# Layer 0's recurrence in three levels of four, its loads requested in the first stage, and the ternary rounding of the L1 matrices on VectorE

## What was changed

The recurrence has three levels: 128 steps are 8 chunks of 4 sub-chunks of 4 steps. The 3 steps inside a sub-chunk run for all 32 sub-chunks, in two halves of 256 columns; three products with A^4 join the ends of the sub-chunks; six carries with A^16 join the chunks; four products correct the ends, and three of 512 columns the rest. Powers made: 2, 3, 4, 8, 12, 16, and the transposes of 2, 4 and 8. AT, A, Cm and D are requested in stage "uin" behind the ternary matrices, the weight sums are spread between its groups, their total and the thresholds move to the start of "scan", the clearing of the slots in device memory moves there too, and the weights and context rows of "x0" are requested there once GpSimd has done nine instructions. GpSimd rounds the three matrices of layer 0; those of layer 1 are rounded by VectorE in four pieces of 1024 columns, three between the corrections and one in "yout". The diff, cut to its core (in the functions `step` to `fix` and the VectorE program the removed lines are left out, and of lines that stay only some are shown):

```diff
 def quantize(pool, core, q, steps, below):
 
-    for i, (w, out) in enumerate(zip(q.raw0 + q.raw1, q.out0 + q.raw1)):
+    for i, (w, out) in enumerate(zip(q.raw0, q.out0)):
         n = w.shape[1] * w.shape[2]
-        if i < 3:
-            w, b = w.rearrange("p k n -> p (k n)"), below[:, 0:n]
-            out = out[:]
-        else:
-            n = min(w.shape[2], L1_DI)
-            w, out = w[:, :, 0:n], out[:, :, 0:n]
-            b = below[:, 0:w.shape[1] * n].rearrange("p (k n) -> p k n", n=n)
+        w, b = w.rearrange("p k n -> p (k n)"), below[:, 0:n]
         steps.then(pool.tensor_scalar(b, w, core.low[:, i:i + 1], None, ALU.is_lt))
-        steps.then(pool.tensor_scalar(out, w, core.high[:, i:i + 1], None, ALU.is_gt))
-        steps.then(pool.tensor_tensor(out, out, b, ALU.subtract))
+        steps.then(pool.tensor_scalar(out[:], w, core.high[:, i:i + 1], None, ALU.is_gt))
+        steps.then(pool.tensor_tensor(out[:], out[:], b, ALU.subtract))
+
+
+def quantize_piece(dve, core, piece, steps, below):
+
+    i, w = piece
+    b = below[:].rearrange("p (k n) -> p k n", n=w.shape[2])
+    steps.then(dve.tensor_scalar(b, w, core.low[:, i:i + 1], None, ALU.is_lt))
+    steps.then(dve.scalar_tensor_tensor(out=w, in0=w, scalar=core.high[:, i:i + 1], in1=b, op0=ALU.is_gt, op1=ALU.subtract))
...
+class Recurrence:
+
+
+    def __init__(self, core, keep):
+        nc = core.nc
+        self.AT, self.A, self.Cm = (keep.enter_context(nc.sbuf_tensor(f"scan_{n}", [P, KD, D], F32)) for n in ("AT", "A", "Cm"))
+        self.Dt = keep.enter_context(nc.sbuf_tensor("scan_Dt", [P, D], F32))
+        self.sums = keep.enter_context(nc.sbuf_tensor("weight_sums", [P, 6], F32))
+        self.below = keep.enter_context(nc.sbuf_tensor("ternary_below", [P, L0_F], F32))
+        q = core.ternary
+        self.pieces = [(i, w[:, k:k + L0_F // n, 0:n]) for i, w, n in zip((3, 4, 5), q.raw1, (L1_DI, L1_DI, D))
+                       for k in range(0, w.shape[1], L0_F // n)]
+        self.a_loaded, self.out_loaded = nc.alloc_semaphore("scan_a_loaded"), nc.alloc_semaphore("scan_out_loaded")
+
+    def request(self, sp, a):
+        for dst, name in ((self.AT, "L0_attn_AT"), (self.A, "L0_attn_A")):
+            sp.dma_start(dst[:], a[name].rearrange("(k p) n -> p k n", p=P)).then_inc(self.a_loaded, 16)
+
+    def request_output(self, sp, a):
+        sp.dma_start(self.Cm[:], a["L0_attn_CmT"].rearrange("(k p) n -> p k n", p=P)).then_inc(self.out_loaded, 16)
+        sp.dma_start(self.Dt[:], a["L0_attn_D"].partition_broadcast(P)).then_inc(self.out_loaded, 16)
...
-    NC = P // J
+    J = 4
+    NC = P // (J * J)
     Q = NB * NC
     with ExitStack() as keep:
 
-        UB = keep.enter_context(core.nc.sbuf_tensor("scan_in", [P, KD, J, Q], F32))
-        l0_attn_inputs(core, a, UB, J, NC)
-        S = keep.enter_context(core.nc.sbuf_tensor("scan_state", [P, KD, J, Q], F32))
-        l0_attn_scan(core, a, UB, S, J, NC, Q)
-        l0_attn_out(core, a, S, NC)
-
-
-def l0_attn_inputs(core, a, UB, J, NC):
+        rec = Recurrence(core, keep)
+        S = keep.enter_context(core.nc.sbuf_tensor("scan_state", [P, KD, J, 1 + J, Q], F32))
+        l0_attn_inputs(core, a, rec, S, J, NC)
+        l0_attn_scan(core, a, rec, S, J, NC, Q)
+        l0_attn_out(core, a, rec, S, J, NC)
...
             q.request(sp, a)
-            sp.wait_ge(b_loaded, 16)
+            rec.request(sp, a)
             load_rest(sp, core, a, rest_loaded)
-            sp.wait_ge(made, 1)
-            clear_slots(sp, core)
+            rec.request_output(sp, a)
             sp.wait_ge(rest_loaded, 32)
...
-                if g == 2:
-                    pe.wait_ge(made, 2)
-                    pe.wait_ge(summed, 6)
-                    pe.matmul(pt, core.ones[:], sums[:], start=True, stop=True).then_inc(total, 1)
-                    pe.wait_ge(thresholds, 1)
...
+            def weight_sum(i, w):
+                if i == 0:
+                    q.wait(dve)
+                if i == 3:
+                    q.second.wait(dve)
+                dve.tensor_reduce(rec.sums[:, i:i + 1], w.rearrange("p k n -> p (k n)"), AX.X, ALU.add,
+                                  apply_absolute_value=True).then_inc(summed, 1)
+
+            matrices = q.raw0 + q.raw1
             for g in range(NG):
-                if g == 2:
-                    weight_thresholds()
                 dve.wait_ge(sig_ready, g + 1)
                 if g >= 2:
                     dve.wait_ge(ub_ready, g - 1)
                 dve.tensor_tensor(u[g % 2][:], gl[:, g, :, :], sg[g % 2][:], ALU.mult).then_inc(input_ready, 1)
                 if g:
                     store(g - 1)
+                    weight_sum(2 * g - 2, matrices[2 * g - 2])
+                    weight_sum(2 * g - 1, matrices[2 * g - 1])
             store(NG - 1)
...
+        AT, A = rec.AT, rec.A
+        q = core.ternary
+        T = {1: AT} | {n: s.sb(f"T{n}", [P, KD, D]) for n in (2, 3, 4, 8, 12, 16)}
+        F = {1: A} | {n: s.sb(f"F{n}", [P, KD, D]) for n in (2, 4, 8)}
+        HALF = J * Q // 2
         below = s.sb("below", [P, KD * L0_F], BF16)
...
+        MADE = ("T2", "F2", "T4", "F4", "T8", "F8", "T16", "T3", "T12")
         block = s.block()
+        first = S[:, :, J - 1, 0, :].rearrange("p k (b c) -> p k b c", c=NC)
+        last = S[:, :, J - 1, J, :].rearrange("p k (b c) -> p k b c", c=NC)
+
+        def fixes(j):
+            return [t[:].rearrange("p k d -> p (k d)") for t in (pp if j % 2 else ph)]
+
+        def columns(j, h):
+            return S[:, :, j, 1 + h * J // 2:1 + (h + 1) * J // 2, :].rearrange("p k c q -> p k (c q)")
 
         @block.sync
         def _(sp):
-            sp.dma_start(power[0][:], a["L0_attn_AT"].rearrange("(k p) n -> p k n", p=P)).then_inc(loaded, 16)
-            sp.dma_start(A[:], a["L0_attn_A"].rearrange("(k p) n -> p k n", p=P)).then_inc(loaded, 16)
-            sp.wait_ge(loaded, 32)
+            clear_slots(sp, core)
+            sp.wait_ge(quantized, 9)
+            core.x0.request(sp, a)
+            core.context.request(sp, a)
 
         @block.gpsimd
         def _(pool):
...
+                if name == "T16":
+                    act.wait_ge(ended, J - 1)
+                    act.wait_ge(zeroed, 1)
+                    act.copy(first[:, :, :, 1], last[:, :, :, 0]).then_inc(carried, 1)
...
+            def step(j, h):
                 if j > 1:
+                    pe.wait_ge(stepped, 2 * (j - 2) + h + 1)
                 for m in range(KD):
                     for k in range(KD):
+                        ins = pe.matmul(ph[h][:, m, :], AT[:, k, bass.ts(m, P)], columns(j - 1, h)[:, k, :],
                                         start=(k == 0), stop=(k == KD - 1))
+                ins.then_inc(step_mm, 1)
+
...
+            def power(n, of, times, halves=range(KD)):
+                out = buffer(f"T{n}")
+                for name in (f"F{of}", f"T{times}"):
+                    if name in MADE:
+                        ready(name)
+                for m in halves:
+                    for k in range(KD):
+                        ins = pe.matmul(out[:, m, :], F[of][:, k, bass.ts(m, P)], T[times][:, k, :],
+                                        start=(k == 0), stop=(k == KD - 1))
+                if KD - 1 in halves:
+                    ins.then_inc(made_mm, 1)
+
+            def turned(n):
+                out = buffer(f"F{n}")
+                ready(f"T{n}")
+                for m in range(KD):
+                    for k in range(KD):
+                        ins = pe.transpose(out[:, m, bass.ts(k, P)], T[n][:, k, bass.ts(m, P)], core.ident[:])
+                ins.then_inc(made_mm, 1)
+
+            def end(c):
+                ready("T4")
+                pe.wait_ge(stepped, 2 * (J - 1))
+                if c > 1:
+                    pe.wait_ge(ended, c - 1)
+                for m in range(KD):
+                    for k in range(KD):
+                        ins = pe.matmul(pf[0][:, bass.ts(m, Q)], T[4][:, k, bass.ts(m, P)], S[:, k, J - 1, c, :],
+                                        start=(k == 0), stop=(k == KD - 1))
+                ins.then_inc(end_mm, 1)
+
+            def carry(c):
                 pe.wait_ge(carried, c - 1)
                 for m in range(KD):
                     for k in range(KD):
+                        ins = pe.matmul(pc[:, NB * m:NB * (m + 1)], T[16][:, k, bass.ts(m, P)], first[:, k, :, c - 1],
+                                        start=(k == 0), stop=(k == KD - 1))
                 ins.then_inc(carry_mm, 1)
+
+            def fix_end(c):
+                if c == 1:
+                    pe.wait_ge(carried, NC - 1)
+                if c > 2:
+                    pe.wait_ge(fixed, c - 2)
                 for m in range(KD):
                     for k in range(KD):
+                        ins = pe.matmul(pf[1 + c % 2][:, bass.ts(m, Q)], T[4 * c][:, k, bass.ts(m, P)],
```

(149 more changed lines are left out.)

53 lines of the change are left out of this document (16 added, 37 removed).

## The computation

```python
# layer 0, attn (a gated state space model): 16 sequences, T = 128, D = 256
u  = gelu(x @ W_u.T + b_u) * sigmoid(x @ W_g.T + b_g)
ub = u @ Bm.T
h[t] = h[t - 1] @ A.T + ub[t]          # the recurrence, t = 0 .. 127
y  = h @ Cm.T + D                      # (as the kernel has it: the skip is added to x + D)
x  = layernorm(x + y)
# layer 0, feed-forward, and layer 1, attn: ternary weights
mean = mean(abs(w));  wq = clip(round(w / mean), -1, 1)
```

## The kernel as it stood

| what | value |
|---|---|
| time, median of 3 runs (lowest, highest) | 2737.99 us (2733.15, 2741.56) |
| time of the profiled execution | 2733.32 us, its span 2731.3 us |
| busy, TensorE (PE) / VectorE (DVE) / ScalarE (ACT) / GpSimd (POOL) | 86% / 48% / 33% / 25% |
| mean granted TensorE clock | 0.936 of full speed |
| 0 to 30 us: PE busy, clock | 23.54 us, 1.00 |
| 30 to 56 us: PE busy, clock | 16.28 us, 0.80 |
| 56 to 129 us: PE busy, clock | 63.65 us, 0.86 |
| 139 to 175 us: PE busy, clock | 22.62 us, 0.87 |
| last projection of "uin" on PE (16 matmuls of 512 columns) | 55.95 us, 7.03 us long |
| sums of absolute weights on VectorE | 22.44 to 37.19 us, 13.4 us busy |
| wait of PE for the thresholds, before 48.98 us | 1.27 us |
| six carries on PE | 112.40 to 124.1 us |
| issue of the weights of "x0" by SP | 143.38 to 154.45 us |
| issue of the context rows | 176.57 us |

### One profiled run, no edit

The page is one execution under the profiler, slowest core; times in us unless marked ns, Lnnn a source line. Parts: engine busy times, 40 slices in busy tenths (PEclk is TensorE's granted clock), DMA queues, the critical chain, the costliest instruction groups (busy, mean ns, idle before and its releaser), DMA issues. The chain is left out here.

```text
span 2731.3 us, 49701 instructions
## 1 busy us (share of the span) xinstructions
PE 2346.7 (86%) x18830; PEld 1856.3 (68%) x18837; DVE 1304.4 (48%) x2845; ACT 911.6 (33%) x1590; POOL 687.8 (25%) x1033
## 2 busy tenths in 40 slices
PE   6959999767979999899988997976987879599992
PEld 2847777533568746699967885653866668389992
DVE  3246666596547631121146773655126787611114
ACT  1123433373325420011122223531225767322223
POOL 0942222241223300022211221220320332123332
PEclk9879999998989999999999998987998999799996
DMA  9020000100020000288830003011540000279994
GB/s 359 1 88 1 0 0 1 32 1 0 0 87 2 2 31 1 98 308 321 318 106 16 0 0 93 2 50 44 156 115 4 2 2 3 93 258 328 322 329 146
DMA packets 163419, 254.08 MB, mean 93 GB/s; under 512 B 17600, under 2 KB 124224, under 8 KB 163008
## 3 DMA queue, kind: packets, MB, share of 16 engines
q1 hardware_dynamic: 154048, 230.89, 24.5%
q0 software_dynamic: 9216, 21.06, 2.8%
HBM read 220.26 MB, written 31.13 MB: 92 GB/s over the span
## 5 line engine op out<-in xcount | busy, mean ns | idle before, releaser
L3354 PE MATMUL te_pU<-te_xsT,te_wu 128*128 128x128 f32 x1952 | 235.3, 278 | 1.6 <-DMA te_wg<-in_L_ffn_gate 0.9
L3354 PEld LDWEIGHTS te_pU<-te_xsT,te_wu 128*128 128x128 f32 x1952 | 232.8, 194 | 5.4 <-issue 2.4
L3375 PE MATMUL te_pY<-te_wd,te_hT 128*128 128x256 f32 x976 | 220.8, 379 | 0.0
L3375 PEld LDWEIGHTS te_pY<-te_wd,te_hT 128*128 128x128 f32 x976 | 180.7, 190 | 22.0
L1122 PE MATMUL x_pB<-early,x_xlT 128*128 128x384 f32 x384 | 137.4, 502 | 4.7 <-DVE x_qn L1349 3.0
L3395 ACT ACTIVATE te_hT<-te_pU 128x512 f32<-128x512 f32 x78 | 46.6, 597 | 242.2 <-PE te_pU L3354 242.2
L2389 DVE TENSOR_REDUCE x_mx<-x_pR 128x8 f32<-128x1024 f32 x64 | 78.5, 1226 | 78.3 <-PE x_pR L2110 78.3
L3393 ACT ACTIVATE te_sg<-te_pG 128x512 f32<-128x512 f32 x44 | 26.3, 597 | 250.5 <-PE te_pG L3354 250.5
L3413 DVE COPY te_ys<-te_pY 128x256 f32<-128x256 f32 x61 | 25.9, 425 | 162.8 <-PE te_pY L3375 162.8
L1122 PEld LDWEIGHTS x_pB<-early,x_xlT 128*128 128x128 f32 x384 | 71.0, 195 | 47.8 <-issue 5.2
L3408 DVE TENSOR_TENSOR te_hT<-te_pU,te_sg 128x512 f32<-128x512 f32 x44 | 30.4, 692 | 149.9 <-ACT te_sg L3393 149.9
(11 more groups left out here) (644 smaller groups left out, 5722.3 us busy)
## 6 DMA issues: line engine op xcount, KB each, us to landing
te_wu<-in_L_ffn_w_upT SPq DMA_DIRECT2D x39, 1024.0 KB, 5.5
te_wd<-in_L_ffn_w_downT SPq DMA_DIRECT2D x39, 1024.0 KB, 5.6
te_wu<-in_L_ffn_up SPq DMA_DIRECT2D x22, 1024.0 KB, 4.9
te_wg<-in_L_ffn_gate SPq DMA_DIRECT2D x22, 1024.0 KB, 7.0
te_wd<-in_L_ffn_down SPq DMA_DIRECT2D x22, 1024.0 KB, 7.6
moe_first<-in_L_ffn_W SPq DMA_DIRECT2D x8, 1024.0 KB, 8.6
xs_slots<-zeros SPq DMA_DIRECT2D x1, 5120.0 KB, 23.5
ys_slots<-zeros SPq DMA_DIRECT2D x1, 5120.0 KB, 35.5
```

The costliest lines, as they stand in the source:

```text
L3354: ins = pe.matmul(out[g][:, m, :], w[:, k, bass.ts(PER * g + m, P)], xsT[:, k, :], start=(k == 0), stop=(k == KD - 1))
L3375: ins = pe.matmul(pY[u][:, 0, :], hT[:, k, :], wd[u][:, k, :], start=(k == 0), stop=(k == KH - 1))
```

## A guess before measuring

TensorE was taken to pace the first 175 us, with waits, and GpSimd's rounding to end level with it in the scan. Scan 26 to 31 us, output stage 3.5, context rows 4: 34 to 38 of 2738, so 2702 us, range 2693 to 2715.

## On the chip

Faster: a run takes 1.0% less time than it did.

| | before | new kernel |
|---|---|---|
| median, 4 runs each (lowest to highest) | 2736.73 us (2733.15 to 2741.56) | 2709.03 us (2703.41 to 2711.68) |
| profiled execution, its span | 2733.32 us, 2731.3 us | 2710.03 us, 2708.2 us |
| busy PE / DVE / ACT / POOL, us | 2346.7 / 1304.4 / 911.6 / 687.8 | 2336.9 / 1315.9 / 908.5 / 659.4 |

The ratio is 0.9896, with a 95% interval of 0.9885 to 0.9908: 27.7 us, or 1.0%, faster. The predicted time was 2702 us; the measured one lies inside its range. The two profiled spans stand 23.1 us apart and not 27.7 us, as the profiled execution of the kernel before was 3.4 us quicker than its median and that of the new kernel 1.0 us slower.

A forecast was written before the change was run, and what follows sets the result against it.

The forecast's parts named there:

- The bound of the scan stage: End of the scan: GpSimd's rounding ends level with TensorE at 142 us; shortening both ends it at 111 to 116 us.
- The first stage: Weight sums: spreading them removes waits of 8.5 and 1.3 us; the stage ends near 56 us instead of 64.7, 9 us.
- The forecast of 5 us for AT and A: Start of the scan: with AT and A already loaded, its first matmul follows at once, 5 us more.
- The matmul sum: TensorE's recurrence in the scan: about 55 us of matmul work instead of 70.8 us, done near 111 us.
- SP holds the block: End of the scan: SP issues the next stage's weights in 11 to 12 us, which may hold the block to about 115 us.
- The pieces of rounding on VectorE stay hidden: Scan: VectorE's rounding pieces, about 2 us each beside corrections of 3.5 us, should stay hidden.
- The output stage without its loads: Output stage: starts without waiting for its loads, state copies of 2.1 us stay ahead of the first product; 3.5 us gained.
- The context rows: Start of the cross-attention: VectorE waits 6.9 us for the context rows; requesting them early gives 4 us.
- Nothing behind 250 us changes: Everything after 250 us: claimed to stay as it was, with no gain or loss.
- the 34 to 38 us of the sum: Whole kernel: all gains of the start together, 34 to 38 us of 2738.
- its strongest rival: Later stages lose in granted clock the start's gain, or clearing transfers hold SP; time 2747 us; slower given 0.01.

## Looking back

### Why the prediction was right, and where it was off

**The bound of the scan stage: right, and the largest part of the gain.** The main cause of the measured gain is that the stage of the recurrence (the scan) ended at 113.0 us instead of 142.4 us. The prediction held that this stage ends with the slowest of several strands, TensorE's recurrence and GpSimd's rounding ending level, so that only both cuts together would pay. With the rounding alone put back on GpSimd the stage ended at 134.3 us, with the 16-step recurrence alone put back at 136.4 us, with both put back at 134.8 us, and with both cuts at 113.0 us. The two cuts together take 21.8 us off the stage's end, of the 29.4 us by which it moved in all; neither alone takes more than 0.5 us. That holds although the second run lost 4.0 us to a wait for a VectorE copy that GpSimd held up: without it the stage would have lasted 78.8 us from its first matmul (an estimate) where it lasted 79.2 us with both put back. In time: 2729.8, 2728.4 and 2724.1 us against 2709.0 us, the kernel before at 2739.1 us beside the three and at 2736.7 us beside the last. So the early loads, spread sums and early requests alone, with both cuts taken back, give 15.0 us of time, about half of the gain, and the two cuts give the other half. That the three differ by up to 6 us, and stand closer to 2709 us than 22 us, comes mostly from the clock in the unchanged code behind them, which took 2555.5 to 2562.1 us (see the last point of this section).

**The first stage: right.** Spreading the sums of absolute weights between the groups was to save about 9 us. The scan stage began at 54.4 us instead of 64.7 us, 10.3 us earlier (53.6 to 55.7 us in the seven traces with this change, so 9 to 11 us). Two effects outside the forecast cancel in it. TensorE's last matmul of the first stage ended 12.1 us earlier, at 50.9 us instead of 63.0 us: behind its 8.5 us wait it had run at a granted clock of 0.80 (the first eight matmuls 5.70 us), and without the wait it ran at 1.00 (3.70 us). But VectorE, with its last sums and copy still to do, ended the stage 3.5 us behind TensorE where it had been 1.7 us. The forecast of 5 us for AT and A held too: the recurrence's first matmul came 0.4 us behind the stage's start instead of 5.1 us.

**The matmul sum: right.** About 55 us were forecast for the new recurrence, ending near 111 us; it took 53.8 us and ended at 108.2 us. GpSimd's nine instructions were forecast to end near 104 us and ended at 102.1 us; the forecast's own terms, a start near 56 us and 45 us of work, give 101 us. The stage's end at 113.0 us lies inside the forecast of 111 to 116 us, 29.4 us earlier than before.

**SP holds the block: right in kind, smaller in size.** The issue of the next stage's transfers behind GpSimd's ninth instruction took 10.5 us and ended at 112.6 us, where about 115 us was forecast. With these requests moved to the next stage the scan ended 0.3 us behind VectorE's last instruction instead of 1.9 us, and in a second pair of traces 0.3 us instead of 2.0 us.

**The pieces of rounding on VectorE stay hidden: nearly.** Each was priced at about 2 us. Two of the three in the scan took 2.0 us, the first 6.1 us, and TensorE waited 0.96 us for VectorE's correction behind it; VectorE finished 2.9 us behind TensorE. It didn't set the end only because SP was 1.5 us later still.

**The output stage without its loads: right.** 3.5 us were forecast; the lead grew from 29.4 us at the stage's start to 32.7 us at its first product, 3.3 us.

**The context rows: mis-sized.** The wait of 6.9 us for them was taken as worth 4 us. It was worth 1.5 us (the lead was 32.6 us at GpSimd's first instruction of the stage and 34.1 us at VectorE's): just ahead of the load stood GpSimd's five preparations (three clearings, two copies), which in the kernel before ended at 178.4 us, 1.8 us before VectorE could start, and which now end that wait. Besides, the wait of 6.9 us began at 173.2 us, 3.3 us before the stage itself began: that part was a wait for the stage, and it stays (VectorE waits 5.4 us in the new kernel, 3.3 us of them ahead of the stage's beginning). A wait named by its last releaser hid both.

**"Nothing behind 250 us changes": this step failed.** At the start of the cross-attention the lead was 34.1 us, inside the 34 to 38 us of the sum; in the profiled pair 11.0 us of it were lost behind that, in unchanged code, all but 0.4 us of it behind 250 us. TensorE's same 18220 matmul records took 2220.7 us instead of 2210.3 us, at a mean granted clock of 0.93 instead of 0.94, the other engines' busy time being the same within 1.5 us; in one stretch of some 40 us at the end of the cross-attention the clock was 0.77 instead of 0.87 and 166 records took 30.15 us instead of 25.64 us. The clock has two levels here, 1.2 and 2.4 GHz, and what changed is how often the lower one was granted. The prediction had named this as its strongest rival, that the later stages lose in granted clock what the start gains, and dismissed it for want of a row; it came true for about a third of the lead in the traces. By the medians it was less: 2736.7 us less the lead of 34.1 us would be 2702.6 us, so the measured 2709.0 us mean some 6.4 us lost (an estimate). That is why 2709 us was measured and not the centre of 2702 us. A second trace of the new kernel lost 9.3 us there; with the requests of the next stage moved, two traces, which came to the cross-attention 3.2 and 4.5 us earlier than the new kernel's, lost only 1.1 and 1.5 us, and the median was 2700.2 us beside 2708.3 us. So the loss is not a fixed cost of the new recurrence; why one variant meets more halvings than another was not settled. The Trainium skill, "TensorE: Matmul & The Clock Gate", Part 1, says that the ratio passed to the array is set "based on how busy the PE has been recently". The traces agree in that the rate differs in unchanged work; which difference ahead of it is responsible no run isolates.

### What to carry to other kernels

When two engines end a stage level, shorten both in one change or neither, and price what comes third (here an issue of transfers, done 1.5 us behind VectorE) and fourth. Read behind the named releaser of a wait, and ask when the wait's stage began: the next thing ready sets what its removal is worth, here 1.5 us of 6.9. In eight traces of six variants of this kernel, one and the same code took between 2551.1 and 2562.1 us, by TensorE's clock, so a difference of that size or below can't be attributed by total times or by a single pair of traces; compare the time at the boundary of the stage.

### What the runs showed of the hardware

A VectorE instruction with all its operands in on-chip memory, none in the matmul's accumulators, can be held up by a GpSimd instruction beside it. The second instruction of the first piece that VectorE rounds took 4.96 us, and 1.28 us once GpSimd was idle, as these rows of the new kernel's timeline of DVE show; GpSimd's own instruction beside it took 4.37 us instead of 4.06:

```profile
96.74 0.42 DVE L894 TENSOR_TENSOR scan_state<-scan_pf,scan_state 128x256 f32<-128x256 f32 x1 [0.47 <-PE scan_pf L820]
97.08 1.08 DVE L263 TENSOR_SCALAR ternary_below<-early,ternary_low 128x1024 f32<-128x1024 f32 x1
98.20 4.96 DVE L264 SCALAR_TENSOR_TENSOR early<-early,ternary_high,ternary_below 128x1024 f32<-128x1024 f32 x1
...
105.17 1.28 DVE L264 SCALAR_TENSOR_TENSOR early<-early,ternary_high,ternary_below 128x1024 f32<-128x1024 f32 x1
...
113.02 2.94 DVE L263 TENSOR_SCALAR ternary_below<-early,ternary_low 128x1024 f32<-128x1024 f32 x1 [1.94 <-PEq L285]
116.00 3.28 DVE L264 SCALAR_TENSOR_TENSOR early<-early,ternary_high,ternary_below 128x1024 f32<-128x1024 f32 x1
```

The piece in the output stage, beside GpSimd's two additions of 5.19 us, took 2.94 and 3.28 us for what takes 0.74 and 1.28 us alone, and with the 16-step recurrence put back one copy of 128x128 elements took 5.40 us, where it had taken 0.21 us in the kernel before. Additions that read one operand from the matmul's accumulators were not touched: 0.69 us each for 512 columns both beside GpSimd's rounding and behind its end. The Trainium skill, "SBUF — State Buffer", section "SBUF: two separate sides", calls the port pair that VectorE and GpSimd share an exclusive lock, "not a bandwidth split", which the instruction that starts first holds for its whole length. The traces agree for the long ones: the copy of 5.40 us, begun 0.33 us behind GpSimd's instruction, ended at 61.08 us and GpSimd's at 61.00 us. They don't bear out who gets it for the shortest: four copies in three traces that began 0.16 to 0.25 us behind a GpSimd instruction were not held up (0.16 to 0.21 us each), and that GpSimd instruction then took 5.64 to 5.69 us instead of 5.45 us. What decides it when both start nearly together was not tried.

Idle time of TensorE can cost again behind it: with 28.2 us of idleness ahead of them the first 24 output products took 13.17 us at a granted clock of 0.76, and with 3.25 us ahead of them 10.60 us at 1.00. But the last idle time alone does not decide it: with 2.83 us ahead of them, in the run with the 16-step recurrence put back and the rounding split, they took 12.28 us at 0.88.
